# First residual of a decoder layer taken from the transposed x, two steps earlier in the program; constants sent behind the conversion of x

## The diff under test

The two residual steps keep their part of the sum but read `x32`, already on the chip, as the stationary operand: four products of 128 columns with the scaled identity, which transpose x into `acc`. They become the first writers of `acc`, at the places 90.00 (behind the last projection step of group 0) and 122.00 (behind the fourth of group 1), where they stood at 636.165 and 734.445. The load of x in natural layout goes. So that the tiles come out in the same order, x is sent with its sequences permuted, and the projections read `xh` and `xl` through a view that undoes this. The context, which overwrites `x32`, now waits for the residual products. Table, identity and mask are sent from ACT's queue after the two conversions of x, in the old order, and the table has a semaphore of its own.

```diff
--- before.py
+++ after.py
@@ -103,7 +103,7 @@
     "load": (152.34,),
 }
 BEGIN = (0.00, 96.30, 195.20, 293.42, 391.70, 489.90, 588.23, 686.58)
-ONCE = {"residual_0": 636.165, "residual_1": 734.445, "mask": 1.56, "context": 793.36, "context_turned": 959.65, "context_low": 858.63, "context_turned_low": 902.04}
+ONCE = {"residual_0": 90.00, "residual_1": 122.00, "mask": 1.56, "context": 793.36, "context_turned": 959.65, "context_low": 858.63, "context_turned_low": 902.04}
 
 
 def order(*names):
@@ -170,7 +170,7 @@
 
 
 
-def decoder_layer(nc, w_qkv, w_out, s_qkv, s_out, s_parts, x_t, x_nat, ctx_nat, ctx_tr, w_ffn, a_gate, a_up, a_down,
+def decoder_layer(nc, w_qkv, w_out, s_qkv, s_out, s_parts, x_t, ctx_nat, ctx_tr, w_ffn, a_gate, a_up, a_down,
                   table_d, mask_d, ident_d, out_d):
     with ExitStack() as ctx:
         def sb(name, shape, dt):
@@ -274,7 +274,9 @@
         wo_centered, low_scaled, wo_scaled, out_done = sem("wo_centered"), sem("low_scaled"), sem("wo_scaled"), sem("out_done")
         f_in = [sem(f"f_in{i}") for i in range(0, IC, WF_LOAD)]
         x_in = [sem("x_in0"), sem("x_in1")]
-        res_in, const_in, scale_in, s32_in = sem("res_in"), sem("const_in"), sem("scale_in"), sem("s32_in")
+        residual_added = sem("residual_added")
+        table_in, const_in = sem("table_in"), sem("const_in")
+        scale_in, s32_in = sem("scale_in"), sem("s32_in")
         ctx_in, ctx_turned_in, small_in = sem("ctx_in"), sem("ctx_turned_in"), sem("small_in")
         consts, xh_ready, xl_ready, centered = sem("consts"), sem("xh_ready"), sem("xl_ready"), sem("centered")
         sums, act_scaled = sem("sums"), sem("act_scaled")
@@ -310,6 +312,9 @@
 
             return p // KC, p % KC
 
+        def by_sequence(columns):
+            return columns.rearrange("p (t a q) -> p a t q", t=TILES, q=SEQ)
+
         def rows_of(half):
             return slice(half * HALF, (half + 1) * HALF)
 
@@ -367,10 +372,8 @@
                 if g >= 2:
                     sp.wait_ge(wo_scaled, g - 1)
                 sp.dma_start(s_rows[:, g % 2], s_parts[:, :, g, :].to_broadcast([P, 2, OUT_W])).then_inc(s_in[g % 2], 16)
-                if g == 2:
-                    sp.dma_start(r2[:], x_nat).then_inc(res_in, 16)
                 if g == 3:
-                    sp.wait_ge(k_rotated, g + 1)
+                    sp.wait_ge(residual_added, TILES)
                     sp.dma_start(c32, ctx_nat).then_inc(ctx_in, 16)
                 if g == 4:
                     sp.dma_start(ct[:], ctx_tr).then_inc(ctx_turned_in, 16)
@@ -418,7 +421,7 @@
                 elif what == "cross_q":
                     pool.wait_ge(block_sum, BLOCKS * g + QUERY[2 * i + 1] + 1)
                     if g == 0:
-                        pool.wait_ge(const_in, 48)
+                        pool.wait_ge(table_in, 16)
                     if g >= 1:
                         pool.wait_ge(q_swapped[i], 2 * g)
                     rotate(nc.gpsimd, q_js[:, i], par, i, 1).then_inc(q_crossed, 1)
@@ -479,11 +482,12 @@
         def _(act):
             act.dma_start(s32[:], s_out).then_inc(s32_in, 16)
             act.dma_start(sc_qkv[:], s_qkv).then_inc(scale_in, 16)
-            for dst, src in ((table, table_d), (ident, ident_d), (mask32, mask_d)):
-                act.dma_start(dst[:], src).then_inc(const_in, 16)
             for arrived, ks in zip(x_in, X_HALVES):
                 act.wait_ge(arrived, 16)
                 nc.scalar.activation(xh[:, ks, :], x32[:, ks, :], ACT.Copy).then_inc(xh_ready, 1)
+            act.dma_start(table[:], table_d).then_inc(table_in, 16)
+            for dst, src in ((ident, ident_d), (mask32, mask_d)):
+                act.dma_start(dst[:], src).then_inc(const_in, 16)
 
             act.wait_ge(s32_in, 16)
             nc.scalar.activation(s_top[:], s32[:], ACT.Copy, scale=S_UNIT).then_inc(s_top_ready, 1)
@@ -503,7 +507,7 @@
                     nc.scalar.activation(part[:, n % 3, 0, :], ring[2 * n % RING][:, 0:TOK], ACT.Copy,
                                          scale=sc_qkv[:, g, i, 0:1]).then_inc(act_scaled, 1)
                 elif what == "mask":
-                    act.wait_ge(const_in, 48)
+                    act.wait_ge(const_in, 32)
                     nc.scalar.activation(identb[:], ident[:], ACT.Copy)
                     nc.scalar.activation(ident_unit[:], ident[:], ACT.Copy, scale=S_UNIT)
                     nc.scalar.activation(mask[:], mask32[:].unsqueeze(1).to_broadcast([P, 8, SEQ]),
@@ -672,7 +676,7 @@
                 elif what in ("cross_k", "cos_k"):
                     dve.wait_ge(block_sum, BLOCKS * g + K + 1)
                     if g == 0:
-                        dve.wait_ge(const_in, 48)
+                        dve.wait_ge(table_in, 16)
                     m, out, done = (1, k_js[:], k_crossed) if what == "cross_k" else (0, k_rot[:, par], k_rotated)
                     if what == "cross_k" and g >= 1:
                         dve.wait_ge(k_swapped, 2 * g)
@@ -856,15 +860,18 @@
                     for c in (2 * half, 2 * half + 1):
                         out = ring[unit_n % RING][:, c % 2 * TOK:(c % 2 + 1) * TOK]
                         lhs = w[:, g, block_i * BLOCK_W + c * HD:block_i * BLOCK_W + (c + 1) * HD]
-                        nc.tensor.matmul(out, lhs, xh[:, c, :], start=True, stop=False)
-                        m = nc.tensor.matmul(out, lhs, xl[:, c, :], start=False, stop=True)
+                        nc.tensor.matmul(out, lhs, by_sequence(xh[:, c, :]), start=True, stop=False)
+                        m = nc.tensor.matmul(out, lhs, by_sequence(xl[:, c, :]), start=False, stop=True)
                     m.then_inc(sums, 1)
                 elif what in ("residual_0", "residual_1"):
 
                     j = int(what == "residual_1")
                     pe.wait_ge(consts, 1)
-                    pe.wait_ge(res_in, 16)
-                    nc.tensor.matmul(acc[j][:], ident_unit[:], r2[:, j, :], start=False, stop=False)
+                    pe.wait_ge(xl_ready, 2)
+                    for k in range(KC):
+                        ins = nc.tensor.matmul(acc[j][:, k * P:(k + 1) * P], x32[:, k, j * P:(j + 1) * P], ident_unit[:],
+                                               start=(k == 0), stop=False)
+                    ins.then_inc(residual_added, 1)
                 elif what == "output":
 
                     j, first = i // 2, i % 2 * 2
@@ -873,8 +880,8 @@
                     for h in range(first, first + 2):
                         cols = slice(h * HID, (h + 1) * HID)
                         high, low = wo[:, g, cols], wo_low[:, par, cols]
-                        begin, end = g == 0 and h == 0, g == NKV - 1 and h == REP - 1
-                        nc.tensor.matmul(acc[j][:], oh[:, par, j, h, :], high, start=begin, stop=False)
+                        end = g == NKV - 1 and h == REP - 1
+                        nc.tensor.matmul(acc[j][:], oh[:, par, j, h, :], high, start=False, stop=False)
                         nc.tensor.matmul(acc[j][:], oh[:, par, j, h, :], low, start=False, stop=False)
                         ins = nc.tensor.matmul(acc[j][:], ol[:, par, j, h, :], high, start=False, stop=end)
                     ins.then_inc(out_done, 1)
@@ -897,7 +904,7 @@
                     pe.wait_ge(block_sum, BLOCKS * g + V + 1)
                     pe.wait_ge(exp_ready, 2 * g + 2)
                     if g == 0:
-                        pe.wait_ge(const_in, 48)
+                        pe.wait_ge(const_in, 32)
                     for t in range(TILES):
                         ins = nc.tensor.transpose(ps_s[:, t * P:(t + 1) * P], v_all[:, par, t * P:(t + 1) * P], ident[:])
                     ins.then_inc(v_turned, 1)
@@ -1111,8 +1118,7 @@
     own = []
     for core in range(CORES):
         own.append({
-            "x_t": x[core].reshape(TOK, KC, P).transpose(2, 1, 0),
-            "x_nat": x[core][by_tile].reshape(TILES, P, HID).transpose(1, 0, 2),
+            "x_t": x[core][by_tile].reshape(TOK, KC, P).transpose(2, 1, 0),
             "ctx_nat": c[core].reshape(TILES, P, HID).transpose(1, 0, 2),
             "ctx_tr": c[core].reshape(SEQS, SEQ, KC, P).transpose(3, 2, 0, 1),
         })
```

## The program it belongs to

```python
# first block: x is 2048 tokens of 512 (32 sequences of 64), spread as 4 sequences to each core
q = hidden_states @ _dequant(q_codes, q_scales)      # 32 heads of 128
k = hidden_states @ _dequant(k_codes, k_scales)      # 8 heads
v = hidden_states @ _dequant(v_codes, v_scales)
...
q = _rope(q)
k = _rope(k)
...
scores = jnp.einsum('bhqd,bhkd->bhqk', q, k) * scale + mask[None, None]
attn = jax.nn.softmax(scores, axis=-1)
out = jnp.einsum('bhqk,bhkd->bhqd', attn, v)
out = out.transpose(0, 2, 1, 3).reshape(b, s, NH * HD)
return out @ _dequant(o_codes, o_scales)
...
x = _layernorm(x + _L0_attn_ref(x, L0_attn_q_codes, L0_attn_q_scales, L0_attn_k_codes, L0_attn_k_scales, L0_attn_v_codes, L0_attn_v_scales, L0_attn_o_codes, L0_attn_o_scales), axis=-1)
x = _layernorm(x + _L0_xattn_ref(ctx_4096, x, ctx_4096), axis=-1)
x = _layernorm(x + _L0_ffn_ref(x, L0_ffn_Wg, L0_ffn_Wu, L0_ffn_Wd, L0_ffn_ag, L0_ffn_au, L0_ffn_ad), axis=-1)
```

## Where the time went without the edit

| what | value |
|---|---|
| time, median of 3 runs | 216.61 us (216.4 to 216.86) |
| profiled execution | 215.74 us, span 213.9 us on its slowest core |
| spans of the 8 cores | 210.3 to 213.9 us |
| PE busy | 183.5 us (86%) |
| DVE busy | 168.3 us (79%) |
| ACT busy | 139.4 us (65%) |
| POOL busy | 86.9 us (41%) |
| chain of waits | PE 72%, DVE 8%, issue 6%, ACT 6%, DMA 4% |

### One profiled run, no edit

One profiled execution on the slowest core, in us unless ns is written; L12 is line 12 of the kernel. 1 busy time (PEld: TensorE's weight loads), 2 busy tenths in 40 slices (PEclk: granted clock), 3 DMA queues, 4 the chain that ended last, 5 costly groups with the idle time before them and its releaser, 6 DMA issues.

```text
span 213.9 us, 4558 instructions; the slowest of 8 cores (210.3 to 213.9 us)
## 1 busy us (share of the span) xinstructions
PE 183.5 (86%) x1532; PEld 126.1 (59%) x1532; DVE 168.3 (79%) x368; ACT 139.4 (65%) x369; POOL 86.9 (41%) x99
## 2 busy tenths in 40 slices
PE   7178495879999999999999997899699888999970
PEld 2045273665766756766776755444377776787840
DVE  0458989899999999999989997356998986443384
ACT  2516649869879599598688597941699874433420
POOL 8305446255273473462362354327478731000002
PEclk9857998899999999999999999999999999999996
DMA  4999999999999999999992600003999950000002
GB/s 118 165 173 171 167 170 229 150 204 209 179 157 147 181 221 154 209 237 170 167 261 52 193 5 0 3 0 61 147 159 156 191 108 0 3 0 3 0 3 98
DMA packets 8086, 26.84 MB, mean 125 GB/s; under 512 B 1184, under 2 KB 1632, under 8 KB 8064
## 3 DMA queue, kind: packets, MB, share of 16 engines
q0 software_dynamic: 3744, 14.81, 41.5%
q1 hardware_dynamic: 3696, 11.35, 23.8%
q10 hardware_dynamic: 624, 0.39, 1.0%
HBM read 40.77 MB, written 0.59 MB: 193 GB/s over the span
## 4 chain that ended last, share of the span: by engine, by line
PE 72%; DVE 8%; issue 6%; ACT 6%; DMA 4%; POOL 2%; POOLq 0%; DVEq 0%; ACTq 0%
PE ring L859 11%; PE ring L860 10%; PE ps_s L892 6%; PE acc L877 5%; PE acc L879 5%; PE acc L878 5%; DMA w<-in_w_qkv 4%; PE ps_o L921 3%; PE acc L1016 2%; PE acc L989 2%; PE ring L967 2%; ACT prob L522 2%; PE acc L1017 2%; PE ring L1008 2%; PE ring L1007 2%
## 5 line engine op out<-in xcount | busy, mean ns | idle before, releaser
L859 PE MATMUL ring<-xh,w 128*128 128x256 f16 x192 | 48.7, 289 | 14.6 <-issue 8.5
L659 DVE SCALAR_TENSOR_TENSOR part<-ring,sc_qkv,part 128x256 f32<-128x256 f32 x96 | 45.1, 476 | 4.5 <-ACT part L503 3.9
L860 PE MATMUL ring<-xl,w 128*128 128x256 f16 x192 | 48.6, 289 | 0.0
L503 ACT ACTIVATE part<-ring,sc_qkv 128x256 f32<-128x256 f32 x48 | 22.9, 477 | 28.5 <-PE ring L860 28.3
L428 POOL TENSOR_TENSOR q_rot<-q_rot,q_sw 128x512 f32<-128x512 f32 x16 | 20.6, 1286 | 41.8 <-ACT q_sw L531 32.5
L859 PEld LDWEIGHTS ring<-xh,w 128*128 128x128 f16 x192 | 20.2, 105 | 27.0 <-issue 16.4
L350 POOL TENSOR_TENSOR q_js<-q_all,table 128x512 f32<-128x512 f32 x16 | 20.3, 1269 | 24.6 <-DVE q_all L659 23.9
L877 PE MATMUL acc<-wo,oh 128*128 128x512 f16 x64 | 24.3, 379 | 0.1
L879 PE MATMUL acc<-wo,ol 128*128 128x512 f16 x64 | 24.3, 379 | 0.0
L878 PE MATMUL acc<-wo_low,oh 128*128 128x512 f16 x64 | 24.3, 379 | 0.0
L860 PEld LDWEIGHTS ring<-xl,w 128*128 128x128 f16 x192 | 19.8, 103 | 4.3 <-issue 0.7
(11 more groups left out here) (143 smaller groups left out, 461.1 us busy)
## 6 DMA issues: line engine op xcount, KB each, us to landing
s_rows<-s_parts SPq DMA_DIRECT2D x8, 1024.0 KB, 18.7
w<-in_w_qkv POOLq DMA_DIRECT2D x6, 768.0 KB, 15.9
wo<-in_w_out POOLq DMA_DIRECT2D x8, 512.0 KB, 18.6
w<-in_w_ffn POOLq DMA_DIRECT2D x5, 768.0 KB, 18.5
w<-in_w_qkv POOLq DMA_DIRECT2D x6, 256.0 KB, 13.0
x<-in_x_t SPq DMA_DIRECT2D x2, 256.0 KB, 5.9
r<-in_x_nat SPq DMA_DIRECT2D x1, 512.0 KB, 19.0
x<-in_ctx_nat SPq DMA_DIRECT2D x1, 512.0 KB, 13.5
```

The costliest lines, as they stand in the source:

```text
L503: nc.scalar.activation(part[:, n % 3, 0, :], ring[2 * n % RING][:, 0:TOK], ACT.Copy, scale=sc_qkv[:, g, i, 0:1]).then_inc(act_scaled, 1)
L659: nc.vector.scalar_tensor_tensor(out, ring[(2 * n + c // 2) % RING][:, c % 2 * TOK:(c % 2 + 1) * TOK], sc_qkv[:, g, block_i, c:c + 1], par ...
L859: nc.tensor.matmul(out, lhs, xh[:, c, :], start=True, stop=False)
L860: m = nc.tensor.matmul(out, lhs, xl[:, c, :], start=False, stop=True)
```

## Expected

Between 100 and 125 us PE's own work was taken to set the time, DVE close behind. Terms -1.1 - 0.4 + 1.3 = -0.2 us took 216.6 to 216.4; a possible stall-free mask made 216.2 likeliest, range 214.6 to 218.0.

## Measured

The edit cost 2.1% of the run time.

The changed kernel took 220.70 us (219.54 to 221.53, 4 runs) where the kernel before took 216.50 us in the same runs: 2.1% slower, ratio 1.0208 with a 95% interval of 1.0176 to 1.0241. The span of its slowest core is 218.6 us, that of before 213.9 us.

A forecast was written before the change was run, and what follows sets the result against it.

The forecast's parts named there:

- the wait for the mask: At ACT's in-order mask step: mask lands at 17 to 20 us, DVE, PE and all behind wait, 1.3 us lost.
- the earlier start: At the first piece of w, under full DMA: the table's 128 KB no longer run beside it, 0.4 us gained.
- strongest way to slower: Mask lands at 20 us or later, a 2.5 us stall runs through, PE's clock rises later: 217.8 us.
- The residual out of the full stage: PE's list between 100 and 125 us: removing two residual products offers 1.7 us, 1.1 us counted on.
- The new places cost nothing: PE's idle stretches of 1.12 and 0.91 us: the moved products, 0.86 us each time, should fit and cost nothing.
- The missing load of natural x: At the start: the missing x_nat load frees DMA that nothing there waited for, with no term in the sum.

## Afterwards

### Why the prediction was wrong: the mask landed six microseconds later and held ACT, DVE and PE

The forecast was 216.2 us with a range up to 218.0; measured were 220.7 us, 2.1% slower than before. It was a sum of three terms: 1.1 us gained by taking the residual products out of PE's full stage, 0.4 us gained by an earlier start, and 1.3 us lost to a wait for the mask.

**Cause of the outcome.** The sending of table, identity and mask behind the conversion of x is the whole loss. Alone, without the new residual, it made the kernel 2.3% slower (221.26 us); the residual part alone made it 0.7% faster (214.44 us). With the residual part in and the table alone sent late it was 0.6% faster (214.95 us), so the table is not it: what hurts is identity and mask. ACT turns them into PE's forms in a step that stands ahead of its fourth scale step. The scale step needs none of them, but ACT takes its steps in the order of the program. On the slowest core ACT stood 7.11 us for the mask, DVE 6.98 us for ACT, and PE 6.87 us; on the eight cores PE stood 3.5 to 6.9 us where its longest gap was 1.1 to 1.2 before. With ACT's mask step and the residual products put behind the landing, and the mask landing just as late, PE's longest gap was 1.1 to 1.7 us and most of the loss was gone (216.96 us, 0.4% above before).

**The term that failed: the wait for the mask.** The forecast saw this wait and its path, but put it at 1.3 us, from a mask that lands at 17 to 20 us. On the slowest core, and that core is what is timed, the mask landed at 21.9 us and ACT's fourth scale step began at 22.81 us instead of 18.04, 4.8 us later. The first output product came 0.8 us later still, and the full stage gave 0.9 us back: together the 4.7 us by which the span grew.

Two things in the estimate were off. The first is the landing. It was pieced together from how long another transfer took and from how far apart landings were. The row of the mask itself was the better guide: 12.9 us from issue to landing before, 13.4 us after. The three transfers came in at 9.9, 12.0 and 15.5 us before, and at 15.7, 18.1 and 21.9 us after, 5.8 to 6.4 us later each, where they were issued 5.7 to 5.9 us later (the mask at 8.5 instead of 2.6 us). Moved behind x, the queue did not get faster, although fewer packets stood ahead in it. The slack before was small: the mask landed at 15.5 us and was taken up at 16.64. The second is where the wait begins. On four cores the mask landed at 17.3 to 17.7 us, inside the guess, and PE still stood 3.5 to 4.1 us there, because ACT was done with its third scale step at 13.4 to 13.7 us. The sum took the earlier start as a gain of its own, but ahead of a wait for a transfer it only makes the wait longer.

The forecast's strongest way to slower had this case, with a clock that rises later, at 217.8 us, 2.9 us short. The clock is the smaller part. Behind the gap the granted clock was 0.50, matmuls of 256 columns took 0.42 us instead of 0.27, and the first residual product, meant to fill an idle stretch, stood in the chain with 1.71 us. But from the fourth scale step to the first output product the slowest core took 30.5 us against 29.6 before, and the median core 30.5 against 29.7. Ahead of that step, from the first weights matmul on, the slowest core lost 5.8 us (7.6 to 13.4) and the median core 4.1 (6.6 to 10.7). The Trainium skill, page "TensorE: Matmul & The Clock Gate", section "What's actually happening", says that the array gets half its clock pulses or all of them, by how busy it has been. This trace agrees: from 20 to 24 us PE was busy 0.12 us, and from 20 to 28 us it had half clock.

**The residual out of the full stage: right.** Forecast 1.1 us. On the slowest cores first to last output product went from 99.3 to 98.4 us, 0.9 us, and to 98.4 us in the kernel with the residual part alone. Of 1.7 us of PE work taken out only half comes back, and the groups of heads show where. From one group's first output product to the next one's, the two groups with the late residual products took 15.6 to 15.7 and 15.4 us on every core of the kernel before and of the one with the sending part alone, and 14.8 us on every core of the five others: 1.4 us gained. The group behind them took 11.4 us with the late products and 11.8 without, on the cores that kept their clock there, which takes 0.5 us of it back. That DVE was close behind (24.14 us busy of 25 in that stage before, 24.79 after) fits the rest, and was not tested.

**The new places cost nothing: right once the clock is up.** With the constants sent first the eight records fit the idle stretch and left 0.19 us of it. In the change itself they did not, as the clock was down. The two parts would add up to 1.6% slower (2.3 less 0.7) where 2.1% was measured, a difference within their intervals. A side of it was missed: with the products there, no core lost its clock between 20 and 32 us; before 5 of 8 did, and with the products placed later, behind the projections of the second group, 7 of 8. That kernel took 215.95 us, 0.4% more than with the products there when each is held against before, within the overlap of the intervals. The residual part alone also got from the first weights matmul to the first output product in 35.3 us in the median, where the kernel before took 36.6. With the products placed later it was 35.7, so most of this is not the filled stretches, and what it is stays open.

**The earlier start: seen, but not for the reason given.** Forecast 0.4 us, because the table no longer runs beside the first weights. The median core started its first weights matmul at 8.8 us instead of 9.4, the slowest at 9.39 instead of 10.45, in kernels whose cores lie 2 us or more apart in it. With the table alone sent late the median was 9.7 us, as in the same kernel with all three sent first, so the table's bytes are not it; with all three late it was 8.8 to 9.2 us in three kernels. In the change it only made PE reach the wait for the mask sooner.

**The missing load of natural x: nothing to see**, as forecast. From the last of the output products to the end it is 66.9 us on the slowest core before and after, and no run took this load away by itself.

### What to carry to other kernels

Before a transfer is sent later, find its first user on every engine that works in order, and compare landing to first use: here 15.5 and 16.64 us, a slack of 1.1 us for a delay of 6. The wait begins where that engine's step ahead is done, on each core. A small transfer under full DMA was costed best here by its own issue-to-landing row moved as a whole, on the slowest core, and not from another transfer's. And a change that joins two parts is worth taking apart at once: one half of this one was 0.7% faster alone.

### What the runs showed of the hardware

A small transfer's time to landing followed what had been sent ahead of it in its own queue only in part. The mask, 32 KB, took 10.0 to 12.9 us on the eight cores with four transfers sent ahead of it on ACT's queue (64 and 96 KB of scales, the table's 128, the identity's 64), and 10.6 to 13.4 us with only table and identity, the DMA engines being busy nearly all the time in both. With the table behind it instead of ahead it took 8.5 to 10.5 us. So the table counted for about 2 us, and the scales for nothing that shows. In the first case x's own load ran beside the mask as well, for its first 2.6 to 4.6 us. The Trainium skill, page "DMA: Bandwidth & Descriptors", section "Queues, rings and completion order", says that each DMA engine goes round its queues a packet at a time. Landings 2.1 to 3.8 us apart on the slowest cores, for transfers of 32 to 128 KB, fit taking turns with the weights, and no run here isolates it.

The granted clock fell behind short idle stretches, not on every core. In the kernel with the products placed later, seven cores whose longest gap between 13 and 27 us was 1.07 to 1.09 us showed a granted clock of 0.53 to 0.73 in a window between 20 and 28 us. On the slowest one PE had been busy 2.21 of the 4 us before its fall from 2.4 to 1.2 GHz. The eighth core had the same longest gap, was busy 2.22 of the same 4 us, and kept 1.00. With the stretches filled PE was busy 3.10 of the same 4 us on its slowest core, and the clock stayed at 1.00 from 20 to 32 us on all eight.
